# A recurrence kernel: r spread over the partitions by VectorE, and the next block's first z products placed between steps

### What does this kernel compute?

```python
# x is (16, 128, 128, 128)
x = x + linear_attention(_ln_c(x), ...)          # the first stage of the kernel
t = x.reshape(16, 128, 16384).transpose(0, 2, 1) # tokens
def ffn(x, W, V, gamma, beta):
    Wx = einsum('bti,hi->bth', x, W)             # 128 x 128
    Wx = (Wx - mean) * rsqrt(var + eps) * gamma + beta   # over all tokens
    def step(yt, wx_t):
        yt = sigmoid(wx_t + yt @ V)              # one token after the other
        return yt, yt
    _, ys = scan(step, zeros, Wx over the tokens)
    return ys
t = t + ffn(_ln_t(t), W, V, gamma, beta)         # _ln_t: (t - m) / sqrt(var + eps) of each token
```

### Which lines change?

`r` no longer goes through TensorE. Behind the first stage VectorE puts it into image-and-time order, TensorE transposes it, ScalarE copies it out of PSUM and stores it as f32 in another layout: partition q of a quarter holds the values of columns q, q + 32, and so on. All four quarters of 32 partitions of `r_t` are loaded with the same data. In the recurrence, `widen` reads each value 32 times over with a stride of zero and transposes 32 x 32 blocks, by which each value stands in all partitions of `r_b` in PSUM; `r_b` has two buffers for each half now. VectorE does one `widen` between two scalings. On TensorE the r products are gone, and the z products of a next block's group 0 stand between the steps of the last group, as within a block. The load of `r` for a block is 4 transfers in place of 3. TensorE's loop body is one block in place of two.

```diff
@@ -29,7 +29,6 @@
 from contextlib import ExitStack
 
 F32 = mybir.dt.float32
-BF16 = mybir.dt.bfloat16
 I32 = mybir.dt.int32
 ALU = mybir.AluOpType
 ACT = mybir.ActivationFunctionType
@@ -49,6 +48,7 @@
 WARM = NG // 2
 RING = 2
 CONTRACT = 1.01
+Q = 32
 HEAD = 8
 FIRST = 16
 D = 7
@@ -65,11 +65,12 @@
     IPM = SEG // ST
     TOK = B * N
     assert J % SG == 0 and IPM % 4 == 0 and ST % T == 0 and SG % XP == 0 and NB % 2 == 0 and CC * GS <= 512
-    assert 3 * NG <= C and WARM % 2 == 0
+    assert WARM % 2 == 0 and CC % Q == 0 and CC == C and C == 4 * Q and XP == 1
     assert NC > FIRST + 8 and NC % 8 == 0 and B >= 4 and B % 2 == 0
 
     x1_s = nc.dram_tensor("x1_scratch", (NB, C, COLS, T), F32).ap()
-    r_s = nc.dram_tensor("r_scratch", (3, NB, XP, T, COLS // XP), BF16).ap()
+
+    r_s = nc.dram_tensor("r_scratch", (NB, Q, COLS // Q, T), F32).ap()
 
 
     x_v = x.rearrange("b c (m s n) -> b c m s n", s=SG, n=SEG)
@@ -89,8 +90,8 @@
         WzT = sb("WzT", [C, C])
         zbias = sb("zbias", [C, 1])
         r_all = sb("r_all", [C, TOK // C])
-        pick = sb("pick", [C, NG, C], BF16)
-        r_t = [sb(f"r_t{p}", [C, XP, GS, COLS // XP], BF16) for p in range(2)]
+
+        r_t = [sb(f"r_t{p}", [C, COLS // Q, T]) for p in range(2)]
         y = [sb(f"y{c}", [C, RING, GS, CC]) for c in range(2)]
         y_start = [sb(f"y_start{c}", [C, CC]) for c in range(2)]
         n_sweeps = sb("n_sweeps", [1, 1], I32)
@@ -118,7 +119,7 @@
                              "s_rstd", "gram_ps", "s_kept", "thT_sb"))
         W_mid, qkv_mid = sem("W_mid"), sem("qkv_mid")
         x1_st = [sem(f"x1_st{i}") for i in range(4)]
-        r_perm, r_split, r_st, r_zero, pick_ok = (sem(s) for s in ("r_perm", "r_split", "r_st", "r_zero", "pick_ok"))
+        r_perm, rT_ps, rT_sb, r_st = (sem(s) for s in ("r_perm", "rT_ps", "rT_sb", "r_st"))
 
         bn_c, bn_ps, bn_var, bn_veps, bn_rstd, bn_w, bn_wps, bn_done = (
             sem(s) for s in ("bn_c", "bn_ps", "bn_var", "bn_veps", "bn_rstd", "bn_w", "bn_wps", "bn_done"))
@@ -128,7 +129,7 @@
         x1_in = [sem(f"x1_in{p}") for p in range(2)]
         out_st = [sem(f"out_st{p}") for p in range(2)]
         start_ok = [sem(f"start_ok{c}") for c in range(2)]
-        r_ps = [sem(f"r_ps{c}") for c in range(2)]
+        r_wide = [sem(f"r_wide{c}") for c in range(2)]
         th_ok = [sem(f"th_ok{c}") for c in range(2)]
         z_done = [sem(f"z_done{c}") for c in range(2)]
         pre_ps = [sem(f"pre_ps{c}") for c in range(2)]
@@ -158,8 +159,8 @@
         minus_half = sa("minus_half", [C, TL])
         veps = sa("veps", [C, 3, TL])
         zeros = sa("zeros", [C, 2 * (C + 1)])
-        rP = sa("rP", [C, IPM, COLS])
-        rS = sa("rS", [C, 3, IPM, COLS], BF16)
+        rP = sa("rP", [C, 2, IPM, CC])
+        rT = sa("rT", [C, 2, SEG])
         cov = sa("cov", [C, C + 1])
         Wz = sa("Wz", [C, C])
 
@@ -287,13 +288,12 @@
             for s in range(NC, NC + 6):
                 tail(Tail(s))
 
+        r_banks = [[bank[3], bank[4]], [bank[6], bank[7]]]
+
         def store_r(eng, half):
-
-            dst = r_s.rearrange("e (i k) x t q -> e k t i (x q)", k=ST // T)
-            for e in range(3):
-                eng.wait_ge(r_split, e + 1)
-                for k in range(half, ST // T, 2):
-                    eng.dma_start(dst[e, k], rS[k * T:(k + 1) * T, e]).then_inc(r_st, 16)
+            for i in range(C // Q):
+                dst = r_s[:, :, half * (CC // Q) + i, :].rearrange("k q t -> q k t")
+                eng.dma_start(dst, rT[i * Q:(i + 1) * Q, half].rearrange("q (k t) -> q k t", t=T)).then_inc(r_st, 16)
 
         a.close()
         x1_t = [sb("x1_t0", [C, COLS, T])]
@@ -302,7 +302,7 @@
         x1_t.append(sb("x1_t1", [C, COLS, T]))
         th_t = [sb(f"th_t{c}", [C, 2, GS, CC]) for c in range(2)]
         z_b = [[bank[1], bank[2]], [bank[3], bank[4]]]
-        r_b = [bank[5], bank[6]]
+        r_b = [[bank[5], bank[0]], [bank[6], bank[7]]]
         out_v = out.rearrange("b c (j k t) -> k c b j t", k=NB, t=T)
         SWEEP = NB * NG
         y0 = [yb[:].rearrange("p (x b j) -> p x b j", x=XP, j=J // XP) for yb in y_start]
@@ -315,13 +315,10 @@
 
         def scan_dma(sp):
             def load_r(blk, p):
-
-                src = r_s[:, bass.ds(blk, 1)].rearrange("e o x (g u) q -> e g (o x) (u q)", u=GS)
-                for e in range(3):
-                    sp.dma_start(r_t[p][e * NG:(e + 1) * NG].rearrange("g x u q -> g x (u q)"), src[e]).then_inc(r_in[p], 16)
+                for i in range(C // Q):
+                    sp.dma_start(r_t[p][i * Q:(i + 1) * Q], r_s[bass.ds(blk, 1)].rearrange("o q i t -> (o q) i t")).then_inc(r_in[p], 16)
 
             sp.wait_ge(bn_done, 1)
-            sp.wait_ge(r_zero, 2)
             load_r(NB - 1, 1)
             sweeps = sp.value_load(n_sweeps[0:1, 0:1], min_val=1, max_val=J)
             with sp.Fori(0, sweeps) as w:
@@ -359,19 +356,7 @@
                     settle(sp)
 
         def scan_tensor(pe):
-            def block_steps(group, p, loaded, start, ahead, skip=0):
-
-                n = NG - skip
-
-                def r_piece(g, c):
-
-                    q, h = (p, g + skip) if g < n else (1 - p, g - n)
-                    if g in (0, n) and c == 0:
-                        pe.wait_ge(r_in[q], 48 * (loaded if q == p else loaded + 1 - p))
-                    if not isinstance(group, int) or group + g > 0:
-                        pe.wait_ge(th_ok[c], group + g)
-                    pe.matmul(r_b[c][:, 0:GS * CC], pick[:, h], r_t[q][:, :, :, c * (CC // XP):(c + 1) * (CC // XP)]
-                              .rearrange("e x u q -> e u x q"), start=True, stop=True).then_inc(r_ps[c], 1)
+            def block_steps(group, start, ahead, n=NG):
 
                 def z_piece(g, u, c):
 
@@ -383,13 +368,9 @@
                         i.then_inc(z_done[c], 1)
 
                 if start is not None:
-                    for g in range(2):
+                    for u in range(GS):
                         for c in range(2):
-                            r_piece(g, c)
-                        if g == 0:
-                            for u in range(GS):
-                                for c in range(2):
-                                    z_piece(0, u, c)
+                            z_piece(0, u, c)
                 for g in range(n):
                     for u in range(GS):
                         for c in range(2):
@@ -401,28 +382,17 @@
                                 last = y[c][:, (g if u else g - 1) % RING, (u - 1) % GS, :]
                             pe.matmul(z_b[c][g % 2][:, u * CC:(u + 1) * CC], VT[:], last, start=False, stop=(u == GS - 1),
                                       skip_group_check=True).then_inc(pre_ps[c], 1)
-                            if g + 1 < n:
+                            if g + 1 < n or ahead:
                                 z_piece(g + 1, u, c)
-                            if u == 1 and (g + 2 < n or ahead and g + 2 == n):
-                                r_piece(g + 2, c)
-                if ahead:
-                    for u in range(GS):
-                        for c in range(2):
-                            z_piece(n, u, c)
-                    for c in range(2):
-                        r_piece(n + 1, c)
-
-            block_steps(0, 1, 1, 1, False, NG - WARM)
+
+            block_steps(0, 1, False, WARM)
             sweeps = pe.value_load(n_sweeps[0:1, 0:1], min_val=1, max_val=J)
             with pe.Fori(0, sweeps) as w:
-
-                half = w * (NB // 2)
                 first = w * SWEEP + WARM
-                block_steps(first, 0, half + 1, w + 2, True)
-                with pe.Fori(0, NB // 2 - 1) as k:
-                    for i in range(2):
-                        block_steps(first + (2 * k + 1 + i) * NG, 1 - i, half + k + 2, None, True)
-                block_steps(first + (NB - 1) * NG, 1, half + NB // 2 + 1, None, False)
+                block_steps(first, w + 2, True)
+                with pe.Fori(1, NB - 1) as k:
+                    block_steps(first + k * NG, None, True)
+                block_steps(first + (NB - 1) * NG, None, False)
 
         def scan_scalar(act):
             def block_steps(group, used, n=NG):
@@ -447,29 +417,43 @@
             def block_steps(group, p, loaded, first, ahead, skip=0):
                 n = NG - skip
 
+                def widen(g, c):
+
+                    q, h = (p, g + skip) if g < n else (1 - p, g - n)
+                    if g in (0, n) and c == 0:
+                        dve.wait_ge(r_in[q], 16 * (C // Q) * (loaded if q == p else loaded + 1 - p))
+                    if not isinstance(group, int) or group + g > 1:
+                        dve.wait_ge(th_ok[c], group + g - 1)
+                    dve.transpose(r_b[c][g % 2][:], r_t[q][:, c * (CC // Q):(c + 1) * (CC // Q), h * GS:(h + 1) * GS]
+                                  .rearrange("p i u -> p u i").unsqueeze(3).to_broadcast([C, GS, CC // Q, Q])).then_inc(r_wide[c], 1)
+
```

(67 more changed lines are left out.)

### Where does the old version spend its time?

How to read it: one execution, slowest core, us unless ns; L and a number is a source line. 1 busy time by engine, 2 the same in 40 slices (tenths; PEclk the granted TensorE clock), 3 DMA queues, 4 the chain that set the end, 5 groups by cost and what they waited for, 6 DMA issues and landing times. The chain is left out here.

```text
span 5008.8 us, 147380 instructions
## 1 busy us (share of the span) xinstructions
PE 4815.9 (96%) x38766; PEld 4482.7 (89%) x38766; DVE 3924.7 (78%) x13465; ACT 3895.2 (78%) x10328; POOL 3783.8 (76%) x5133
## 2 busy tenths in 40 slices
PE   7899999999999999999999999999987999999996
PEld 6799999999999999999999999999876999999995
DVE  7899999999999999999999989999864444444442
ACT  5688888888888888888888888888874666666664
POOL 5688888888888888888888878888772667666664
PEclk9999999999999999999999999999998999999998
DMA  2355555555555555555555555555475788988896
GB/s 59 91 151 148 146 149 146 148 146 148 147 148 146 149 146 144 150 144 150 143 151 144 150 143 151 143 151 150 133 196 217 183 244 251 237 227 244 242 252 152
DMA packets 1692439, 821.25 MB, mean 164 GB/s; under 512 B 1095328, under 2 KB 1623584, under 8 KB 1689936
## 3 DMA queue, kind: packets, MB, share of 16 engines
q1 hardware_dynamic: 1690528, 816.80, 58.0%
q10 hardware_dynamic: 1584, 0.79, 0.1%
HBM read 413.17 MB, written 270.01 MB: 136 GB/s over the span
## 5 line engine op out<-in xcount | busy, mean ns | idle before, releaser
L502 POOL TENSOR_TENSOR x_t<-x_t,y 128x512 f32<-128x512 f32 x512 | 770.4, 1528 | 426.3 <-ACT y L436 426.3
L436 ACT ACTIVATE y<-bank,zbias 128x128 f32<-128x128 f32 x2112 | 775.7, 367 | 391.2 <-PE bank L402 258.3
L458 DVE TENSOR_TENSOR th_t<-x_t,bank 128x512 f32<-128x512 f32 x528 | 529.6, 1045 | 646.1 <-PE bank L373 564.6
L402 PE MATMUL bank<-y,VT 128*128 128x128 f32 x4216 | 869.2, 289 | 10.8 <-issue 10.1
L380 PE MATMUL bank<-th_t,WzT 128*128 128x128 f32 x4224 | 807.2, 277 | 12.3 <-DVE th_t L458 12.0
L662 PEld LDWEIGHTS bank<-WqT,xh 128*128 128x128 f32 x4096 | 538.7, 192 | 245.3 <-issue 245.3
L402 PEld LDWEIGHTS bank<-y,VT 128*128 128x128 f32 x4216 | 671.5, 189 | 59.6 <-issue 13.0
L805 ACT ACTIVATE onT<-bank,orstd 128x128 f32<-128x128 f32 x1920 | 547.3, 368 | 139.9 <-POOL orstd L897 139.1
L380 PEld LDWEIGHTS bank<-th_t,WzT 128*128 128x128 f32 x4224 | 636.9, 193 | 20.3 <-DVE th_t L458 20.1
L787 ACT ACTIVATE thT<-bank,srstd 128x128 f32<-128x128 f32 x1920 | 547.3, 368 | 80.9 <-POOL srstd L878 51.4
L919 POOL TENSOR_TENSOR rstd<-veps,minus_half 128x4 f32<-128x4 f32 x512 | 530.8, 1037 | 76.2 <-POOL veps L915 1.2
(11 more groups left out here) (150 smaller groups left out, 11335.3 us busy)
## 6 DMA issues: line engine op xcount, KB each, us to landing
xin<-in_x SPq DMA_DIRECT2D x512, 256.0 KB, 2.9
qin<-q_image SPq DMA_DIRECT2D x512, 256.0 KB, 2.7
x2in<-in_x SPq DMA_DIRECT2D x512, 256.0 KB, 2.9
x_scratch<-x1o SPq DMA_DIRECT2D x1024, 128.0 KB, 2.1
out<-x_t SPq DMA_DIRECT2D x256, 512.0 KB, 6.5
r_t<-r_scratch SPq DMA_DIRECT2D x51, 32.0 KB, 2.2
r_scratch<-rS SPq DMA_DIRECT2D x3, 256.0 KB, 21.0
r_scratch<-rS ACTq DMA_DIRECT2D x3, 256.0 KB, 21.4
```

The costliest lines, as they stand in the source:

```text
L402: pe.matmul(z_b[c][g % 2][:, u * CC:(u + 1) * CC], VT[:], last, start=False, stop=(u == GS - 1), skip_group_check=True).then_inc(pre_ps[c], 1)
L436: act.activation(y[c][:, g % RING, u, :], z_b[c][g % 2][:, u * CC:(u + 1) * CC], ACT.Sigmoid, bias=zbias[:]).then_inc(y_sb[c], 1)
L458: dve.tensor_tensor(th_t[c][:, g % 2].rearrange("p u (x q) -> p u x q", x=XP), x1_t[q][:, c * CC:(c + 1) * CC, h * GS:(h + 1) * GS].rearra ...
L502: pool.tensor_tensor(dst, dst, y[c][:, g % RING, :, :].rearrange("p u (x q) -> p q x u", x=XP), ALU.add).then_inc(slot_free[c], 1)
```

### How fast was the old version?

| what | us |
|---|---|
| median of 3 runs | 5005.75 (5003.59 to 5006.83) |
| profiled execution | 5010.61 |
| its span | 5008.8 |
| PE busy | 4815.9 (96%) |
| DVE busy | 3924.7 (78%) |
| ACT busy | 3895.2 (78%) |
| POOL busy | 3783.8 (76%) |
| recurrence, from its first product to the end | 3790 to 5009 |

### Did it help?

New time over old: 1.0066, so slower.

| | us |
|---|---|
| before, median of 4 runs | 5005.9 (5003.59 to 5006.83) |
| changed, median of 4 runs | 5038.3 (5037.61 to 5039.70) |
| ratio changed / before | 1.0066, 95% interval 1.0048 to 1.0083 |

The account below looks back on a forecast made before the run. Group steps (3.80 us) and the DMA loop over two blocks were taken to bound the recurrence. Savings of 50 us (sixteen blocks), 3 us (warm groups) and 2 us (r preparation) gave 5006 - 55 = 4951 us; predicted 4953 us, range 4922 to 4995.

Parts of the forecast that it names:

- The r products add 0.36 us to a group, and the new floor is 3.80 us: Recurrence, TensorE: four steps of 0.95 us make 3.80 us; two r products bring a group to 4.16 us.
- a shorter preparation of `r`: Before the recurrence: preparing r gets shorter, but the first x1 block must land as well; counted as 2 us.
- A spread takes 0.75 to 1.0 us and fits: Recurrence, VectorE: two 128x512 spreads beside the 2.01 us scaling pair make 3.5 to 4.0 us in a 3.80 us group.
- The way to a slower kernel that the prediction named: Recurrence, VectorE: spread takes 1.4 us, a group 4.8 us, kernel ends near 5110 us; slower overall got 0.10.
- The DMA loop also sets the time: Recurrence: DMA limits the gain, so not 0.36 us for each of 264 groups (95 us); sixteen blocks give 50 us.
- the chain over two blocks: Recurrence: 68.6 us from last sigmoid to landing, then z products and 16 groups; 139.2 us before, 134.5 us after.
- one more group of 3.8 us: Block ends: next block's z is wanted one group earlier, so two blocks count 17 groups of 3.80 us, not 16.
- The start of the sum: Kernel before, recurrence: two blocks take 72.7 us plus 16 groups of 4.16 us, 139.2 us.
- such a gain, 0.7 us a block: Block ends: z products no longer stand alone and the second scaling no longer waits for a late r product; 0.7 us.

### Why was the prediction wrong?

The prediction was 4953 us (its sum gives 4951 us); measured were 5038.3 us, against 5005.9 us before. The change has two parts, and they were timed apart. With r spread by VectorE and the z products left behind a block's last step, the kernel took 4942.6 us. With only the z products moved, and r still spread by TensorE, it took 5067.2 us. The cause of the slowdown is the new place of the next block's first z products (the products of `WzT` with the scaled `x1`). In the changed kernel it alone costs 96 us (5038.3 less 4942.6).

**How it costs that.** Each engine runs in order. With the z products of block k+2 between the last steps of block k+1, the last group waits until the load of `x1` for block k+2 has landed. The stores of block k+1 wait for that last group, and the load of block k+3 into the same buffer waits for these stores. So each block goes round one ring: about 1.2 us from landing to the first product, 6.1 us for the last group up to its last sigmoid, 3.5 us of sigmoid and adds, 41.5 us from the last add through the stores to the start of the load, 21.9 us of load. That is 74.2 us, although TensorE has only 61 us of work for a block: in a run that left out half of each block's stores a block took 61.1 us and TensorE never waited. With the z products behind the last step the last group doesn't wait for the load. The stores and the load run under the other buffer's block, and a block took 66.8 us on average.

**"The r products add 0.36 us to a group, and the new floor is 3.80 us": right.** The changed kernel's groups take 3.79 us where nothing stops them. In the profiled executions the first store of the recurrence began 8.2 us earlier than before (3900.05 against 3908.24 us), and 24 groups lie ahead of it, for which 0.36 us each make 8.6 us. The 2 us that the prediction counted for a shorter preparation of `r` did not appear: the first z product began at 3792.25 us, before the change at 3791.90 us.

**"A spread takes 0.75 to 1.0 us and fits": right in what follows, a little high in size.** It took 0.715 us. The scaling beside it was not slowed (1.03 us against 1.045 us), and VectorE was not what limited a group. The way to a slower kernel that the prediction named, a spread of 1.4 us that fills VectorE, did not occur; the kernel became slower in another way.

**"The DMA loop also sets the time": the right resource, the wrong loop.** The prediction laid the chain over two blocks: 68.6 us from the last sigmoid to the landing, then the block's 16 groups. To this it added one more group of 3.8 us because the z products are wanted earlier, which gave 134.5 us for two blocks. This is the step that failed. Moving the consumer of the load ahead of the last group does not lengthen the loop over two blocks by a group; it puts the last group, and with it the stores of the current block, behind the landing. The two buffers then no longer work under each other, and two blocks took 148 us (2 x 73.8) in place of the 134.5 us forecast. For the order that keeps the z products behind the last step, the same chain without the extra group is 68.6 + about 4 + 16 x 3.8 = 133.4 us, and the average measured was 133.7 us. That agreement is in part luck: in two blocks of that run (from 4166.83 us) the parts were 66.7 us from the last sigmoid to the landing, 6.1 us to the end of the z products and 61.9 us of groups.

The start of the sum was off too, by less. The prediction took the DMA loop to set the time of the kernel before as well, 139.2 us for two blocks; 141.3 us were measured. There TensorE's z products waited only 7.2 us in 900 us, and the chain of waits passes through 3 of the 14 loads. What set a block's length was TensorE's own stream: 16 groups of 4.16 us and some 4 us between the blocks (from 4045.82 to 4049.41 us, for one: z products that stand alone, an `r` product, and 1.38 us of which the profile shows no wait).

**The same placement without the DMA's limit is a gain.** With half of each block's stores left out, early z products gave 4840.7 us and late ones 4863.8 us (one run each): 23 us, or 1.5 us a block. The prediction counted such a gain, 0.7 us a block, for the z products that no longer stand alone, but not the ring that swallows it.

**The clock makes it worse.** In the block whose rows stand below, TensorE stands still for 9.4 us before the last group, and on average over the blocks it is 9.6 us (130.1 us in 1000 us, 73.8 us a block). That group then runs at a granted clock of about 0.5, the lower level of 1.2 GHz: each product takes 0.43 us there, where 0.22 us is the value at a granted clock of 1.00 (2.4 GHz), and the group takes 6.1 us instead of 3.8 us. The windows view of the changed kernel:

```profile
4176.90:4186.30 9.40, 0.00 (x0) 0.00 (x0) 1.03 (x2) 0.34 (x1) 2.44 (x2) 0.77 0.77 335
4186.30:4192.40 6.10, 5.79 (x26) 5.49 (x27) 5.14 (x7) 1.84 (x5) 0.00 (x0) 0.52 0.00 0
4192.80:4200.00 7.20, 7.20 (x62) 7.05 (x61) 6.43 (x8) 5.42 (x16) 6.03 (x4) 1.00 0.37 78
```

The Trainium skill, "TensorE: Matmul & The Clock Gate", Part 1: The HAM clock gate, describes a gate that passes half of the pulses of 2.4 GHz when TensorE has been idle and all of them when it has been busy. By that rule, the trace agrees: no product for 9.4 us, then a granted clock of 0.52, then 1.00.

The excess of 2.3 us a block, over 14 blocks, is some 32 us of the changed kernel's time. This is an estimate from rows, as no run kept the clock up while TensorE waited, and part of the excess is the start of a group on an empty pipeline. It is not all a part of the 96 us: with the z products behind the last step TensorE waited too, about once in two blocks, and ran at a granted clock of 0.50 behind that wait:

```profile
4234.73 0.80 PE L365 MATMUL bank<-th_t,WzT 128*128 128x128 f32 x2 [5.25 <-DVE th_t L442]
...
4236.20:4242.20 6.00, 5.95 (x28) 5.95 (x29) 6.00 (x8) 1.10 (x3) 0.00 (x0) 0.50 1.04 215
```

The mean granted clock over the blocks was 1.00 before the change, 0.97 with the z products behind the last step and 0.92 in the changed kernel. How much of the 96 us is the clock's is not shown.

**The two parts don't add.** Next to the late z products the spread is worth 63 us (5005.9 to 4942.6; 65 us against the runs of before on the same chip); next to the early ones 29 us (5067.2 to 5038.3). Once the ring sets a block's time, 15 of a block's 16 groups are off it, and making them shorter gains nothing there. The one group on the ring did not get shorter either: up to its last sigmoid it took 5.7 us with `r` by TensorE and 6.1 us with `r` by VectorE, in one block each. Yet the mean block went from 75.0 to 73.8 us, some 17 of the 29 us. That is mostly the `x1` load, which landed after 23.2 us (median) with `r` by TensorE and after 21.8 us with `r` by VectorE. Why is open. The layout and the loads of `r` differ between the two, and so does TensorE's loop body: with `r` by TensorE the DMA queue for instructions moved 1.08 MB in the 900 us from 4000 us on, in the changed kernel nothing. No run changed one of these alone. With late z products the load took 21.9 us against 23.2 us before, so a part of those 63 us too is the load's.

### What carries over to other kernels?

With two buffers, an in-order engine and a load that lands just in time, write down for each wait that is moved earlier which release stands behind it in the same stream. If the release of buffer A comes after the wait for buffer B, the stores and the load of one buffer no longer run under the other buffer's block, and the period is store plus load plus the work between them. A chain that was measured over two blocks must be drawn again from the new order of the code; adding the moved group to it is not enough. A filling of gaps that spares 1.5 us a block is worth trying only if the load still lands in time when it is wanted a whole group earlier; here it had nothing to spare, as the scaling already waited for the load 14 times, 5.8 us each on average, in the blocks of the kernel before.

### What did the runs show of the hardware that was not expected?

- VectorE's transpose of 32x32 blocks of f32, 128x512 from a stride-zero source into PSUM, took 0.715 us. The product of the same size, which reads `x1` with a stride of 256 bytes, took 1.03 us. The Trainium skill, "Vector Engine (DVE) Microarchitecture Reference", section 3.8 The reshape front-end and per-opcode configuration, says of the transpose mode that it is "Pipelined to sustain one element per cycle per lane". No run here varied the size, so the rate itself isn't shown.
- One 8.4 MB block takes about 22 to 23 us to load, in long runs of bytes, and its store of the same size in packets of 256 bytes takes about 42 us from the first issue to the last landing. No run varied the packets alone, and the directions differ too, so that their size is the reason is not shown. In the kernel before, in the stretch of one block's stores, the packets keep the 16 DMA engines busy for 97.0% of the time, at 201 GB/s:

```profile
DMA packets 30708, 7.85 MB, mean 201 GB/s; under 512 B 30705, under 2 KB 30705, under 8 KB 30705
```

and in the stretch of a load, for 91.6% of the time at 383 GB/s:

```profile
DMA packets 145, 8.42 MB, mean 383 GB/s; under 512 B 15, under 2 KB 15, under 8 KB 15
```
